# Attention with a two-expert feed-forward gate: from a dense expert stage to token sorting on the chip, expert tiles run between attention's chunks

## The chip, the cores and the metric

The kernel runs on one core of a Trainium2 chip. The metric is the device time of one execution in microseconds (us). Three runs of the kernel before took 1109.58, 1111.69 and 1110.7 us; the median is 1110.7 us. All numbers below come from one profiled execution of that kernel. PE is TensorE (matmul), PEld its weight loads, DVE is VectorE, ACT is ScalarE, POOL is GpSimd, SP is SyncE, which here issues transfers. "Line L875" is line 875 of the kernel named in the sentence; lines of the changed kernel are called so.

## The reference, cut to what matters

There are 4096 tokens of width 256, 8 experts and one attention head of width 256.

```
xn = layernorm(x)
q, k, v = xn Wq^T + bq, xn Wk^T + bk, xn Wv^T + bv
qk = q k^T                                              # 4096 x 4096
theta = 0.5 + 0.2 sigmoid(qk) + 0.15 tanh(qk) + 0.1 relu(qk)
s = (softmax(theta) v) Wo^T + bo
gates = softmax(xn gate_w^T + gate_b)                   # 8 experts
top_gates, top_idx = top_k(gates, 2)
g = silu(sum over the two: top_gates * (xn expert_w[top_idx]^T + expert_b[top_idx]))
out = x + s * g
```

Only two of the eight experts count for a token. The products are made in three passes of fp32r halves (high x high, high x low, low x high), so each product costs three matmuls.

## The kernel before, in words

A tile is 128 tokens, a group two tiles (256 tokens); there are 16 groups. A chunk is four tiles of keys against the 256 queries of one group, 1024 columns on 128 partitions; the eight chunks of one group of queries are a unit, so there are 16 units and 128 chunks. Each engine's program is written out by hand, in its own order, with semaphores between the engines. Nothing schedules it.

The kernel has three stages.

1. **Start.** SP and ACT load the weights and all of `x` (`x_all`). PE folds Wq into Wk and Wo into Wv, DVE computes the layer-norm terms of the first eight tiles, and the expert weights are split into `ew_hi` and `ew_lo`, in SBUF.
2. **Groups** (`body` of each engine, 16 times). For group f: `normalise`, transposes into `ps_x` (L202), values and gate logits (L534), keys (L170), each split into a high and a low half. Queries go to DRAM (`query_scratch`). For group u = f - 1 all eight experts are computed on both tiles: `expert` on PE, 48 matmuls of 512 columns per group, six for a tile and a pair of experts (L560), and `expert` on DVE, which multiplies each expert's output by the token's weight and adds it to `acc` (L729, L731). The weight is zero for the six experts not chosen. `silu` writes the gate to DRAM (`silu_gate_scratch`).
3. **Attention** (the last `ExitStack`). The loop counter s runs over slots. In slot s PE computes the scores of chunk s (24 matmuls, L875) and weighs the values with chunk s - 10 (24 matmuls, L888 to L890). ACT makes the two exponentials of chunk s - 9 (L936, L937) and the two tanh of chunk s (L942, L943). DVE takes the running maximum, adds the terms of chunk s - 1 (L961, L979, L982) and subtracts the maximum from chunk s - 8 (L989). POOL makes the low half of the weights of chunk s - 9 (L1014, two halves) and, in two slots of each unit, finishes a tile (bias, gate, residual: L1020, L1023, L1026). SP loads queries, gates and `x`, and stores the output. The chunks wait in `ring`, ten deep. `th`, which holds the second tanh, has two buffers, so that ACT can fill one while DVE reads the other. The first ten slots have no weighing and the last ten no scores.

A step that the change speaks of waits on: `scores` (PE to ACT), `tanh_done` (ACT to DVE), `a_done` and `b_done` (the two sums of a chunk, DVE), `shifted` (DVE to ACT), `exp_done` (ACT to POOL), `plo_done` (POOL to PE) and `pv_done` (PE to ACT and POOL).

## Time and profile before

| | |
|---|---|
| median of three runs | 1110.7 us |
| the profiled execution | 1110.7 us, its span 1108.9 us (1.8 us lie around it) |
| PE busy | 1015.0 us, 92% of the span |
| DVE busy | 889.4 us, 80% |
| ACT busy | 601.5 us, 54% |
| POOL busy | 515.1 us, 46% |
| granted TensorE clock, mean | 0.982 |
| bytes moved by DMA | 45.82 MB, mean 41 GB/s |

Shares of busy time are averages over the three stages. PE's busy time counts overlapping matmuls once, and the pitch from one matmul to the next is shorter than the duration of one, since they are pipelined. Idle time of an engine that is not the last to be waited for costs nothing.

### The profile page before, as it was taken

The page shows a single profiled execution, that of the slowest core. Times are in us where ns is not written, and L with a number is a line of the kernel's source. Part 1 is how long each engine was busy: PE and PEld are TensorE (multiplying, and loading weights), DVE is VectorE, ACT ScalarE, POOL GpSimd, SP SyncE. Part 2 cuts the span into 40 slices and gives each one's busy share as a digit, 9 for nine tenths or more (in the row PEclk, how much of TensorE's full clock was granted, in tenths as well). Part 3 has the DMA queues.
Part 4 walks back from the last instruction along what each step waited for, and adds up shares of the span by engine and source line. Part 5 has one row for each costly group of instructions (what it writes and reads, how often), then busy time and mean ns, then how long its engine had stood idle before and what let it go on. Part 6 is the DMA issues. An engine that isn't in the chain of part 4 may idle for free.

```text
span 1108.9 us, 18838 instructions
## 1 busy us (share of the span) xinstructions
PE 1015.0 (92%) x7532; PEld 963.1 (87%) x7532; DVE 889.4 (80%) x1327; ACT 601.5 (54%) x728; POOL 515.1 (46%) x404
## 2 busy tenths in 40 slices
PE   5689889889967999999999999999999999999975
PEld 4577777777756999999999999999999999999975
DVE  7676676676749998989898898988989898898970
ACT  3232332323125667667676666766657676666753
POOL 3020000000000657667475665757657475665766
PEclk8889999999989999999999999999999999999999
DMA  8112212111120001010000100001010000100101
GB/s 277 47 39 76 77 39 76 58 58 67 39 67 20 2 20 46 3 49 30 20 30 20 48 18 32 30 20 48 1 49 29 20 30 20 49 29 1 30 1 39
DMA packets 36652, 45.82 MB, mean 41 GB/s; under 512 B 3003, under 2 KB 28116, under 8 KB 36308
## 3 DMA queue, kind: packets, MB, share of 16 engines
q1 hardware_dynamic: 35200, 43.53, 12.1%
q8 instruction: 59, 0.97, 0.4%
q10 hardware_dynamic: 1364, 1.08, 0.3%
q14 instruction: 29, 0.24, 0.1%
HBM read 27.82 MB, written 16.78 MB: 40 GB/s over the span
## 4 chain that ended last, share of the span: by engine, by line
PE 71%; DVE 15%; issue 8%; POOL 3%; ACT 2%; DMA 1%; POOLq 0%; SPq 0%; ACTq 0%; DVEq 0%
PE ps_s L875 24%; PE ps_e L560 15%; PE ps_w L888 9%; PE ps_w L890 8%; PE ps_w L889 8%; DVE th L979 3%; DVE ring L989 2%; PE ps_v L534 2%; POOL p_lo L1014 2%; PE ps_x L170 2%; DVE high L958 2%; DVE acc L731 2%; DVE high L961 1%; DVE key_lo L182 1%; PE ps_x L202 1%
## 5 line engine op out<-in xcount | busy, mean ns | idle before, releaser
L1014 POOL TENSOR_TENSOR p_lo<-ring,p_hi 128x512 fp32r<-128x512 f32 x256 | 388.6, 1540 | 331.3 <-ACT ring L937 331.3
L875 PE MATMUL ps_s<-q_hi,key_hi 128*128 128x256 f32 x1024 | 293.4, 287 | 16.3 <-DVE th L979 8.4
L888 PE MATMUL ps_w<-vals,p_hi 128*128 128x258 f32 x1024 | 291.8, 285 | 16.0 <-ACT att L949 11.3
L875 PE MATMUL ps_s<-q_hi,key_lo 128*128 128x256 f32 x1024 | 290.1, 283 | 0.0
L875 PE MATMUL ps_s<-q_lo,key_hi 128*128 128x256 f32 x1024 | 290.0, 283 | 0.0
L890 PE MATMUL ps_w<-vals,p_lo 128*128 128x258 f32 x1024 | 289.9, 283 | 0.0
L889 PE MATMUL ps_w<-vals,p_hi 128*128 128x256 f32 x1024 | 289.3, 283 | 0.0
L936 ACT ACTIVATE p_hi<-ring 128x1024 fp32r<-128x1024 f32 x128 | 135.9, 1062 | 159.5 <-PE ps_w L890 80.0
L875 PEld LDWEIGHTS ps_s<-q_hi,key_hi 128*128 128x128 f32 x1024 | 196.0, 191 | 18.7 <-issue 9.5
L888 PEld LDWEIGHTS ps_w<-vals,p_hi 128*128 128x128 f32 x1024 | 194.7, 190 | 20.0 <-ACT att L949 14.3
L982 DVE SCALAR_TENSOR_TENSOR ring<-ring,th 128x1024 f32<-128x1024 f32 x128 | 196.6, 1536 | 4.4
L875 PEld LDWEIGHTS ps_s<-q_lo,key_hi 128*128 128x128 f32 x1024 | 196.3, 192 | 0.0
L875 PEld LDWEIGHTS ps_s<-q_hi,key_lo 128*128 128x128 f32 x1024 | 196.2, 192 | 0.0
L890 PEld LDWEIGHTS ps_w<-vals,p_lo 128*128 128x128 f32 x1024 | 194.6, 190 | 0.0
L889 PEld LDWEIGHTS ps_w<-vals,p_hi 128*128 128x128 f32 x1024 | 194.5, 190 | 0.0
L942 ACT ACTIVATE ring<-ps_s 128x1024 f32<-128x1024 f32 x128 | 131.1, 1024 | 84.4 <-PE ps_s L875 84.4
L961 DVE TENSOR_TENSOR high<-ps_s,high 128x1024 f32<-128x1024 f32 x112 | 136.5, 1219 | 42.3 <-ACT th L943 40.8
L989 DVE TENSOR_TENSOR ring<-ring,ps_m 128x1024 f32<-128x1024 f32 x128 | 154.6, 1212 | 13.3 <-PE ps_m L903 13.3
L979 DVE SCALAR_TENSOR_TENSOR th<-ps_s,th 128x1024 f32<-128x1024 f32 x128 | 155.3, 1213 | 0.0
L731 DVE SCALAR_TENSOR_TENSOR acc<-ps_e,wts,acc 128x256 f32<-128x256 f32 x224 | 103.6, 476 | 47.8 <-PE ps_e L560 47.5
L937 ACT ACTIVATE ring<-ring 128x1024 f32<-128x1024 f32 x128 | 133.6, 1044 | 0.0
L943 ACT ACTIVATE th<-ps_s 128x1024 f32<-128x1024 f32 x128 | 130.6, 1020 | 0.0
(152 smaller groups left out, 1169.4 us busy)
## 6 DMA issues: line engine op xcount, KB each, us to landing
x_in<-in_x SPq DMA_DIRECT2D x30, 256.0 KB, 3.0
query_scratch<-qs_hi SPq DMA_DIRECT2D x16, 256.0 KB, 3.2
query_scratch<-qs_lo SPq DMA_DIRECT2D x16, 256.0 KB, 3.3
silu_gate_scratch<-g_sb SPq DMA_DIRECT2D x16, 256.0 KB, 2.2
q_hi<-query_scratch SPq DMA_DIRECT2D x16, 256.0 KB, 2.7
q_lo<-query_scratch SPq DMA_DIRECT2D x16, 256.0 KB, 3.0
g_in<-silu_gate_scratch SPq DMA_DIRECT2D x16, 256.0 KB, 3.1
out_y<-y_out SPq DMA_DIRECT2D x16, 256.0 KB, 2.2
```

The source lines that it names most:

```text
L560: mm = nc.tensor.matmul(ps_e[bank][:], left, right, start=n == 0, stop=n == 3 * KD - 1)
L875: mm = nc.tensor.matmul(ps_s[:, s % 2, bank * BANK + b * GW:bank * BANK + (b + 1) * GW], left, right, start=i == 0, stop=i == 3 * KD - 1)
L888: nc.tensor.matmul(ps_w[:, t, 0:VO], hi, vals[:, tile, 0:VO], start=tile == 0, stop=False)
L889: nc.tensor.matmul(ps_w[:, t, 0:D], hi, vals[:, tile, VO:VW], start=False, stop=False)
L890: mm = nc.tensor.matmul(ps_w[:, t, 0:VO], lo, vals[:, tile, 0:VO], start=False, stop=tile == NT - 1)
L936: nc.scalar.activation(p_hi[:, e % 2], ring[:, e % RING], ACT.Exp, scale=0.1)
L937: nc.scalar.activation(ring[:, e % RING], ring[:, e % RING], ACT.Exp, scale=0.1).then_inc(exp_done, 1)
L961: nc.vector.tensor_tensor(high[:], ps_s[:, s % 2], high[:], ALU.max).then_inc(high_done, 1)
L979: nc.vector.scalar_tensor_tensor(th[:, s % 2], ps_s[:, s % 2], 0.0, th[:, s % 2], ALU.max, ALU.add).then_inc(a_done, 1)
L982: nc.vector.scalar_tensor_tensor(ring[:, s % RING], ring[:, s % RING], 1.5, th[:, s % 2], ALU.mult, ALU.add).then_inc(b_done, 1)
L989: nc.vector.tensor_tensor(row, row, ps_m[:, 0:1, :].broadcast_to([P, KPC, GW]), ALU.subtract).then_inc(shifted, 1)
L1014: nc.gpsimd.tensor_tensor(p_lo[:, e % 2, cols], ring[:, e % RING, cols], p_hi[:, e % 2, cols].bitcast(F32), ALU.subtract).then_inc(plo_don ...
```

## The change

The dense expert stage goes. In its place:

- **Groups.** The stage makes only values, gate logits and keys, with two PSUM buffers each (`ps_x`, `ps_v`, `ps_k`). The normalised tokens go to DRAM (`norm_scratch`), the expert weights are split on POOL, and both halves go to DRAM (`expert_scratch`). SP then fills `sorted_scratch` (71 x 128 rows) with zeros.
- **Ranking**, in the first slots of attention: DVE picks the two best experts of all tokens at once (`choose`), two matmuls and a scan on POOL count how many tokens each expert has before each token, and DVE gives each of the 8192 (token, expert) pairs a row (`place`) in a list sorted by expert, in which each expert starts at a tile of 128 rows. 71 tiles hold any such list.
- **Scatter.** POOL writes the rows of each tile twice into `sorted_scratch` by indirect DMA, 64 in all: 16 ahead of its first `low_part`, then three in each slot.
- **Experts.** From slot 28 to 98 one tile of 128 sorted rows per slot: SP loads the rows and the weights of that tile's expert (its number is read from SBUF), PE makes two transposes, one bias matmul and six matmuls, ACT and DVE make the halves, ACT copies the result and SP stores it in `expert_out_scratch`.
- **Gather.** From slot 101 on one token tile per slot: POOL fetches the two rows of each token by two indirect DMAs; ACT, DVE, ACT and DVE weigh, add, take tanh and multiply; POOL multiplies by the attention output and adds `x` (`finish`) three slots later. Attention's output of the first 14 units waits in DRAM (`attention_scratch`). The bias `bo` is folded into the values.
- `th` has one buffer instead of two, and ACT waits for `b_done` of chunk s - 1 ahead of the second tanh of chunk s.

```diff
+MT = 2 * NT + E - 1
+EARLY_SCATTERS = 16
+SCATTERS_PER_SLOT = 3
+E0 = 28
+M0 = E0 + MT + 2
...
+                    for f in range(NG):
+                        sp.wait_ge(xn_ready, f + 1)
+                        sp.dma_start(rows_of(xn_dram, f * GT, GT), xn[:, f % 2]).then_inc(xn_stored[f % 2], 16)
+                        sp.wait_ge(xt_lo, f + 1)
+                        for part, tile in enumerate((st_hi, st_lo)):
+                            sp.dma_start(q_dram[f, part], tile[:, f % 2].bitcast(F32)).then_inc(q_stored[f % 2], 16)
+                        if f >= NG - len(EW_PARTS):
+                            store_expert_part(f - NG + len(EW_PARTS))
...
+                    sp.wait_ge(pool_const, 9)
+                    for j in range(0, MT, 8):
+                        n = min(8, MT - j)
+                        sp.dma_start(rows_of(xs_dram, j, n), zero[:].rearrange("p (o d) -> p o d", o=1).broadcast_to([P, n, D])
+                                     ).then_inc(zeroed, 16)
...
+                    for f in range(NG):
+                        values_gates(f)
+                        if f + 1 < NG:
+                            xn_transposes(f + 1)
+                        keys(f)
...
+                    scratch_stored(sp)
...
+                    load_queries(0)
+                    load_queries(1)
...
+                    def load_expert(j):
+                        after(sp, xe_ready, j - 1)
+                        sp.dma_start(xg[:, j % 2], xs_dram[j * P:(j + 1) * P, :]).then_inc(x_loaded[j % 2], 16)
+                        e = sp.value_load(expert_of[0:1, j:j + 1], min_val=0, max_val=E - 1)
+                        after(sp, y_ready, j)
+                        sp.dma_start(w_e[:].bitcast(F32), ew_dram[bass.ds(e, 1)].rearrange("o p a k d -> (o p) a k d")).then_inc(w_loaded, 16)
+                        sp.dma_start(b_e[:].bitcast(F32), eb_dram[bass.ds(e, 1)].rearrange("o a d -> (o a) d")).then_inc(w_loaded, 16)
...
+                    def expert_transposes(j):
+                        pe.wait_ge(x_loaded[j % 2], 16 * (j // 2 + 1))
+                        after(pe, y_read, j)
+                        for k in range(KD):
+                            tr = nc.tensor.transpose(ps_e[:, 0, k * P:(k + 1) * P], xg[:, j % 2, k * P:(k + 1) * P], ident[:])
+                        tr.then_inc(xe_ready, 1)
+
+                    def expert(j):
+                        pe.wait_ge(w_loaded, 32 * (j + 1))
+                        pe.wait_ge(xe_low, j + 1)
+                        nc.tensor.matmul(ps_e[:, 1, :], ones_r[:], b_e[:], start=True, stop=False)
+                        n = 1
+                        for k in range(KD):
+                            for left, right in passes(xe_hi[:, k, :], xe_lo[:, k, :], w_e[:, 0, k, :], w_e[:, 1, k, :]):
+                                mm = nc.tensor.matmul(ps_e[:, 1, :], left, right, start=False, stop=n == 3 * KD)
+                                n += 1
+                        mm.then_inc(y_ready, 1)
...
                             nc.scalar.activation(ring[:, s % RING], ps_s[:, s % 2], ACT.Tanh)
-                            nc.scalar.activation(th[:, s % 2], ps_s[:, s % 2], ACT.Tanh, scale=0.5).then_inc(tanh_done, 1)
+                            after(act, b_done, s)
+                            nc.scalar.activation(th[:], ps_s[:, s % 2], ACT.Tanh, scale=0.5).then_inc(tanh_done, 1)
+                        i = s - M0 - 1
+                        if 0 <= i < NT:
+                            act.wait_ge(gathered[i % 2], 32 * (i // 2 + 1))
+                            act.wait_ge(gate_ready, 1)
+                            nc.scalar.activation(yg[:, i % 2, 0], yg[:, i % 2, 0], ACT.Copy, scale=gate[:, 0, i:i + 1]).then_inc(part_ready, 1)
+                        i = s - M0 - 2
+                        if 0 <= i < NT:
+                            act.wait_ge(acc_ready, i + 1)
+                            after(act, g_ready, i)
+                            nc.scalar.activation(tnh[:], yg[:, i % 2, 0], ACT.Tanh).then_inc(tnh_ready, 1)
...
+                    def scatter(n):
+                        i, which = divmod(n, 2)
+                        pool.wait_ge(staged[i % STAGES], 16 * (i // STAGES + 1))
+                        nc.gpsimd.indirect_dma_start(xs_dram, bass.IndirectOffsetOnAxis(place[:, which, i:i + 1], 0),
+                                                     stage[:, i % STAGES], None).then_inc(spread_out[i % STAGES], 16)
+
+                    def gather(i):
+                        after(pool, g_ready, i - 1)
+                        for which in range(2):
+                            nc.gpsimd.indirect_dma_start(yg[:, i % 2, which], None, ys_dram,
+                                                         bass.IndirectOffsetOnAxis(place[:, which, i:i + 1], 0)).then_inc(gathered[i % 2], 16)
...
+                    pool.wait_ge(zeroed, 16 * ((MT + 7) // 8))
+                    for n in range(EARLY_SCATTERS):
+                        scatter(n)
+                    n = EARLY_SCATTERS
+                    for s in range(EXP_LAG, LAST + 1):
                         e = s - EXP_LAG
+                        if e < NCH:
                             low_part(e, 0)
                             low_part(e, 1)
+                        for n in range(n, min(n + SCATTERS_PER_SLOT, SCATTERS)):
+                            scatter(n)
+                            n += 1
...
+                        if 0 <= s - M0 < NT:
+                            gather(s - M0)
+                        for i in range(NT):
+                            if s == finish_slot(i):
+                                finish(i)
```

The order on PE within one expert slot of the changed kernel, after the first half of the scores of chunk 28 (`xg` the sorted rows, `w_e` the weights of the tile's expert):

```order
L721 MATMUL ps_e<-ident,xg 128x128 x2
L680 MATMUL ps_s<-q_hi,key_hi 128x256
L680 MATMUL ps_s<-q_lo,key_hi 128x256
...
L695 MATMUL ps_w<-vals,p_lo 128x258
L727 MATMUL ps_e<-b_e,ones_r 128x256
L731 MATMUL ps_e<-w_e,xe_hi 128x256 x2
L731 MATMUL ps_e<-w_e,xe_lo 128x256
L731 MATMUL ps_e<-w_e,xe_hi 128x256 x2
L731 MATMUL ps_e<-w_e,xe_lo 128x256
L693 MATMUL ps_w<-vals,p_hi 128x258
```

Before, the last matmul of the first half of the weighing is followed at once by the first of the second half (`ps_w` the weighed values), and no other product stands in a slot:

```order
L888 MATMUL ps_w<-vals,p_hi 128x258
L889 MATMUL ps_w<-vals,p_hi 128x256
L890 MATMUL ps_w<-vals,p_lo 128x258
L888 MATMUL ps_w<-vals,p_hi 128x258
L889 MATMUL ps_w<-vals,p_hi 128x256
L890 MATMUL ps_w<-vals,p_lo 128x258
```

Nine matmuls are thus new in each of 71 slots.

POOL before, over one unit of attention (`p_lo` the low half of the weights, then the finish of a tile):

```order
L1014 TENSOR_TENSOR p_lo<-ring,p_hi 128x512 x14
L1020 TENSOR_TENSOR att<-att,o_bias 128x256
L1023 TENSOR_TENSOR att<-att,g_in 128x256
L1026 TENSOR_TENSOR y_out<-att,x_in 128x256
L1014 TENSOR_TENSOR p_lo<-ring,p_hi 128x512 x2
```

POOL after, two slots of scattering (at slot 9) and two of gathering (at slot 105):

```order
L980 DMA sorted_scratch<-stage,place 9088x256 x16
L994 TENSOR_TENSOR p_lo<-ring,p_hi 128x512 x2
L980 DMA sorted_scratch<-stage,place 9088x256 x3
L994 TENSOR_TENSOR p_lo<-ring,p_hi 128x512 x2
L980 DMA sorted_scratch<-stage,place 9088x256 x3
...
L994 TENSOR_TENSOR p_lo<-ring,p_hi 128x512 x2
L986 DMA yg<-expert_out_scratch,place 128x256 x2
L1004 TENSOR_TENSOR xa<-xa,g_ring 128x256
L1006 TENSOR_TENSOR xa<-xa 128x256
L994 TENSOR_TENSOR p_lo<-ring,p_hi 128x512 x2
```

Three indirect transfers follow `p_lo` in 16 slots, and two transfers and two operations follow it in most slots from 101 on.

SP after, at the end of the group stage and the start of attention:

```order
L258 DMA expert_bias_scratch<-eb_hi 8x256
L258 DMA expert_bias_scratch<-eb_lo 8x256
L262 DMA sorted_scratch<-zero 128x8x256 x8
L262 DMA sorted_scratch<-zero 128x7x256
L599 UNCONDITIONAL_BRANCH
L604 DMA q_hi<-query_scratch 128x512
L604 DMA q_lo<-query_scratch 128x512
```

The zeros, 9.3 MB, stand ahead of the first queries on the same queue. Before, the last gate's store and nothing larger stands there.

## Rows read from the trace of the kernel before

**Rows 1.** Busy time by stretch: PE, PEld, DVE, ACT, POOL; clock, DMA share, GB/s
```profile
0.00:23.50 23.50, 11.26 (x48) 9.11 (x48) 16.00 (x53) 8.84 (x13) 6.10 (x12) 0.93 0.96 324
23.50:319.50 296.00, 251.68 (x1287) 209.07 (x1288) 202.91 (x683) 79.20 (x172) 27.91 (x41) 0.96 0.18 60
```

**Rows 2.** The chain that ended last, from 500 to 600 us: start, us, piece
```profile
506.24 0.47 ACT att L949
...
509.88 2.86 PE ps_s L875 x24
...
544.33 0.22 PE ps_m L897 x2
...
553.57 0.48 ACT att L949
```

**Rows 3.** DVE in order of time, from 355 to 363 us
```profile
355.32 0.42 DVE L971 TENSOR_REDUCE high_q<-ps_m 128x2 f32<-128x256 f32 x1
...
357.73 1.22 DVE L958 TENSOR_SCALAR high<-ps_s 128x1024 f32<-128x1024 f32 x1
358.86 1.22 DVE L979 SCALAR_TENSOR_TENSOR th<-ps_s,th 128x1024 f32<-128x1024 f32 x1
360.11 2.18 DVE L982 SCALAR_TENSOR_TENSOR ring<-ring,th 128x1024 f32<-128x1024 f32 x1
362.22 1.21 DVE L989 TENSOR_TENSOR ring<-ring,ps_m 128x1024 f32<-128x1024 f32 x1
```

**Rows 4.** ACT in order of time: the first tanh and the first two exponentials
```profile
322.42 1.03 ACT L942 ACTIVATE ring<-ps_s 128x1024 f32<-128x1024 f32 x1 [10.51 <-PE ps_s L875]
...
357.85 1.06 ACT L936 ACTIVATE p_hi<-ring 128x1024 fp32r<-128x1024 f32 x1 [3.21 <-DVE ring L989]
...
363.46 1.06 ACT L936 ACTIVATE p_hi<-ring 128x1024 fp32r<-128x1024 f32 x1 [1.78 <-DVE ring L989]
```

**Rows 5.** POOL's groups from 420 to 1060 us
```profile
L1014 POOL TENSOR_TENSOR p_lo<-ring,p_hi 128x512 fp32r<-128x512 f32 x218 | 331.0, 1540 | 222.5 <-ACT ring L937 222.5
```

**Rows 6.** The start in order of time: ACT, DVE and the first value matmul
```profile
20.32 0.60 ACT L209 CAST st_hi<-ps_x 128x512 fp32r<-128x512 f32 x1
...
22.82 0.68 DVE L213 TENSOR_TENSOR st_lo<-ps_x,st_hi 128x512 fp32r<-128x512 f32 x1
...
23.55 0.39 PE L534 MATMUL ps_v<-vg_hi,st_hi 128*128 128x264 f32 x1 [1.35 <-DVE st_lo L213]
```

**Rows 7.** DVE's groups up to 322 us: the layer norm's statistics
```profile
L289 DVE BATCH_NORM_STATS2 stats<-x_all 128x6 f32<-128x256 f32 x32 | 11.1, 413 | 5.8 <-DMA x_all<-in_x 5.8
```

**Rows 8.** SP's issue of three loads; DMA issues: KB each, us to landing
```profile
4.98 9.98 SPq L266 DMA_DIRECT2D x_all<-in_x  x3
...
x_all<-in_x SPq DMA_DIRECT2D x3, 1024.0 KB, 15.3
x_all<-in_x ACTq DMA_DIRECT2D x1, 1024.0 KB, 6.6
q_lo<-query_scratch SPq DMA_DIRECT2D x16, 256.0 KB, 3.0
```

**Rows 9.** POOL in order of time: expert split, a contended and a free pair
```profile
13.43 2.35 POOL L282 TENSOR_TENSOR ew_lo<-ew,ew_hi 128x1024 fp32r<-128x1024 f32 x1 [11.69 <-ACT ew_hi L380]
...
359.93 3.52 POOL L1014 TENSOR_TENSOR p_lo<-ring,p_hi 128x512 fp32r<-128x512 f32 x2 [74.07 <-ACT ring L937]
...
1078.03 2.52 POOL L1014 TENSOR_TENSOR p_lo<-ring,p_hi 128x512 fp32r<-128x512 f32 x2
...
1105.63 0.72 POOL L1026 TENSOR_TENSOR y_out<-att,x_in 128x256 f32<-128x256 f32 x1
```

**Rows 10.** SP in order of time: issue of one 256 KB transfer
```profile
313.18 0.37 SPq L837 DMA_DIRECT2D q_hi<-query_scratch  x1
```

**Rows 11.** Around the slots without scores: a late weighing matmul, DVE's last reciprocal
```profile
1061.69 0.28 PE L890 MATMUL ps_w<-vals,p_lo 128*128 128x258 f32 x1
...
1100.62 0.17 DVE L1005 RECIPROCAL rinv<-ps_w 128x2 f32<-128x2 f32 x1 [23.49 <-PE ps_w L890]
```

More of the change, by code:

```diff
@@ L53 @@
 VW = VO + D
+EARLY_TILES = 12
 SIDE = 0.0625
@@ L368, in _, with normalise @@
+                    mm.then_inc(products, 1)
+                    pe.wait_ge(vb_ready, 1)
+                    pe.wait_ge(kb_ready, 1)
+                    for f in range(NG):
[3 more added lines that the diff above has]
+                        keys(f)
                 @block.scalar
                 def _(act):
+                    def normalise(f):
+                        act.wait_ge(shift_ready, 1 if f < TPP // GT else 2 if f < 2 * TPP // GT else 3)
+                        after(act, xt_ready, f - 1)
+                        after(act, xn_stored[f % 2], 16 * (f // 2))
+                        for t in range(GT):
+                            tile = f * GT + t
+                            last = nc.scalar.activation(xn[:, f % 2, t, :], x_all[:, tile, :], ACT.Identity,
+                                                        scale=rstd[:, tile:tile + 1], bias=shift[:, tile:tile + 1])
+                        last.then_inc(xn_ready, 1)
@@ new lines, in _ @@
+                    dve.wait_ge(vb_steps, 2)
+                    nc.vector.tensor_tensor(v_bias[low, :], ps_o[low, 0:VG], v_bias[low, :].bitcast(F32), ALU.subtract).then_inc(vb_ready, 1)
+                    dve.wait_ge(products, 5)
+                    nc.vector.tensor_tensor(k_bias[:], k_bias[:], ps_c[:, 8:12:2], ALU.add).then_inc(kb_ready, 1)
+                    dve.wait_ge(kb_ready, 1)
+                    for f in range(NG):
+                        if f < XPARTS - 1:
+                            statistics(dve, f + 1)
+                        if f + 1 < NG:
+                            xn_low(f + 1)
+                        value_low(f)
+                        key_low(f)
```

1100 lines of the change are left out of this document (515 added, 585 removed).

## The prediction

> **What bounds the kernel now.** I read the busy time by stretch first, because the change replaces one stretch and thins another. The group stage, from 23.5 to 319.5 us, takes 296 us and PE is busy for 252 of them [rows 1]; most of that is the dense experts, 768 matmuls of 512 columns (L560). Then the chain of waits: in attention one unit of eight chunks ends 47.3 us after the one before (506.24 to 553.57) [rows 2], so a slot takes 5.92 us. The same chain gives the cause: 24 matmuls follow each other in 2.86 us, 0.12 each [rows 2], and the 48 of a slot make 5.76. DVE, read in order of time, is close behind: maximum, first sum, second sum and shift start 1.13, 1.25 and 2.11 us after one another [rows 3], and a slot paced by DVE is 5.61 us (357.85 to 363.46 on ACT) [rows 4]. Its L982, which reads two SBUF tiles, takes 2.18 us beside POOL and some 1.2 alone. POOL spends 2 x 1.54 = 3.1 us of a slot on `p_lo` and otherwise waits for ACT [rows 5]. So there are 2.8 us of room on POOL and almost none on PE or DVE. The change takes work from PE in the group stage and puts less of it into attention, but gives POOL a new kind of work there.
>
> **Start and groups.** The first value matmul of the groups now starts at 23.55 us [rows 6]. Ahead of it come new small steps (a bias product with `minus`, three copies into `v_bias`, the correction of `k_bias`), between 1.5 and 6 us; I take 4, so 27.5. A group is then 12 + 14 matmuls and 4 transposes at 0.12 us, 3.6 us of PE. Its chain is longer: values 1.7, transposes 0.6, ACT's high half 0.60, DVE's low half 0.68 [rows 6], and handovers, 3.85 us; the keys fit beside ACT and DVE. Sixteen groups are 62 us. DVE's statistics of 24 tiles now stand ahead of the low halves, 24 x 11.1/32 = 8 us [rows 7], of which I put 7 on the path. The matmuls end near 97 us.
>
> The stores end later. SP stores 0.75 MB a group, and 4 MB of expert halves behind the last four groups: 7 MB from about 80 us on. Three loads of 1 MB took SP 9.98 us to issue, 3.3 us per MB [rows 8], and the first 23.5 us ran at 324 GB/s [rows 1]. At that rate all lies in DRAM near 105 us. POOL's splits, at most 2 x 2.35 us for a part [rows 9], keep up. Then 8.9 MB of zeros go out ahead of the first queries on SP's queue. That later transfers stand behind earlier ones is in the trace: the `x_all` loads behind the expert weights took 15.3 us to land, ACT's own of the same size 6.6 [rows 8]. So the zeros cost 8.9 x 3.3 = 30 us, and the queries land at about 136 us. PE is cold by then, as before: its first 24 matmuls took 5.3 us up to the first tanh at 322.42 [rows 4]. The first tanh is at 141 instead of 322: **-181 us**. DVE's choice of experts for all tokens, some 14 operations of 256 columns at 0.42 us [rows 3] with handovers, 7 us, runs while the zeros go out; without that cover it costs 7.
>
> **Slots 0 to 8.** They took 357.85 - 322.42 = 35.4 us [rows 4], 3.94 each, bound by DVE. With one `th` buffer the second tanh waits for the second sum, and behind it on ACT stands all of the next slot: maximum 1.13, sums 1.25 and 1.2, tanh 1.03, handovers 0.15 make 4.75 [rows 3, 4], **+7**. About 20 small DVE operations (gates, bases, places, tile map) at 0.35 on average are **+7**. In steady slots the same loop, 4.75, is shorter than PE's 5.76 and costs nothing. The rows of the sorted list are known 29 us after the first tanh; 16 scatters are then just done when slot 9 wants POOL, 52 us after it.
>
> **What one indirect transfer costs POOL.** This decides the sum, and no row shows one. From below it is SP's issue of a 256 KB transfer, 0.37 us [rows 10]; from above POOL's longest operation, 2.35 [rows 9]. The issue must at least go through 128 row numbers and push what SP pushes: the nearest rows are a POOL operation on 128x256, 0.72 [rows 9], and the 0.37, and I take their sum, 1.1, as 1.15 with its wait. The Trainium skill ("DMA: Bandwidth & Descriptors", Latency and other measured facts) gives about 1 us for such an issue by software; by that estimate the sum would be 17 us lower, and no row here shows it.
>
> **Scatters, slots 9 to 24.** POOL: 3.1 + 3 x 1.15 + 0.2 = 6.7 us, against a slot of 5.61 [rows 4]. PE waits for `plo_done`, 16 x 1.1 = **+17**.
>
> **Experts, slots 28 to 98.** PE gets two transposes, 0.22 [rows 2], and seven matmuls at 0.12, 1.06 us; 71 x 1.06 = **+75**. ACT's two copies and DVE's low half (about 0.45 each) fit: DVE 5.6 + 0.45 against 6.98. The weights of the next tile are loaded only when this tile's matmuls have ended, and are wanted 1.43 + 2.87 + 0.22 + 1.43 = 5.95 us later. 512 KB lie between 256 KB, 3.0 us, and 1024 KB, 6.6 [rows 8], so 4.2, and 1 for the two issues: 0.7 to spare. This is tight.
>
> **Gathers, slots 101 to 127.** POOL: `p_lo` 3.1, two transfers 2.3, multiply and add 2 x 0.72 [rows 9] and 0.35 of contention: 7.2 us. Behind each `gather`, which waits for DVE's last operation of the slot, stand `finish` and the next `p_lo`, for which PE waits a slot later. The other loop (tanh, weigh, add, multiply, maximum, sums) is 6.1 to 7.1 us by the same rows, just below. 27 x (7.2 - 5.92) = **+35**. In slots 128 to 132 POOL needs 6.7, in 133 to 135 4.1, in two more the old 3.8: 53 us for what took 38.6 (about 1062 to 1100.6) [rows 11]: **+15**. The bias addition is gone from the end, 2 x 0.8 with its handover [rows 9]: **-2**.
>
> **Sum.** -181 + 14 + 17 + 75 + 35 + 15 - 2 = -27 on the span of 1108.9: 1082. With the 1.8 us around it 1084; the profiled execution took 1110.7, which is also the median.
>
> **The bounds.** At 0.37 us a transfer the scatters are free, the gather slots go at the other loop's 6.6 (+18) and the end at +5: -71, 1040. At 2.35 the scatters are +76 and the first 16 another 15 late, the gathers +99, the end +27: +123, 1234. Between 1.15 and there each 0.1 us on a transfer is 11 us (48 + 54 + 10 transfers on the path), so the change stops paying at 1.15 + 27/112 = 1.39. The zeros' rate is known only for loads: at 200 GB/s they and the stores before would be 23 us later. The small steps of the start give 2 us either way.
>
> **Rival 1, POOL's transfers cost 1.7 us: slower.** The same sum with 0.55 us more on 112 transfers, +62, and 4 for the first sixteen: 1148. For it: DVE and POOL hinder each other wherever both read SBUF, L982 2.18 against 1.2 and `p_lo` 3.52 against 2.52 for a pair [rows 3, 9], and the gather slots add two more DVE operations with two SBUF inputs. Against: POOL has those operations a quarter of the time at most. The Trainium skill says the same of the issue itself ("SBUF — State Buffer", SBUF: two separate sides: a POOL transfer's descriptors wait while DVE holds the shared port). The slowed rows agree for operations; by that rule an issue that meets L982 costs up to 1.2 us more, which is this rival.
>
> **Rival 2, the zeros do not hold up the queries: faster still.** If queries pass them, attention starts at 108 us and the sum is 28 to 30 us less: 1054. For it: attention's loads in the trace move little and land in 3.0 us [rows 8]. Against: the 15.3 us of the queued loads.
>
> **Rival 3, the expert weights come late.** If 512 KB take 5.5 us, each expert slot is 0.55 longer, +39: 1123.
>
> **The numbers.** I give my sum 0.50, rival 1 0.25, rival 2 0.17, rival 3 0.08. The sum's own range is 1055 to 1115. A difference under 0.2%, 2.2 us, can't be told from none. Faster: nearly all of the sum's half, rival 2 and a little of 3, 0.67; within 0.2% 0.05; slower 0.28. The range for 8 in 10 is 1040 to 1140: it takes in rival 2 and the lower bound of a transfer, and rival 1 up to about 1.6 us.
>
> **What the profile after would show.** The first tanh near 141 us, and PE waiting before it for a query load; 5.9 us slots replaced by about 7.0 from slot 28 to 98 with PE at full pitch (a wait for `w_e` there is rival 3); PE waiting for `p_lo` in slots 9 to 24 and from 101 on, with POOL full (its issue rows give the price; above 1.4 us is rival 1). I am wrong if the start lies 20 us off, or if the gather slots are paced by ACT and DVE instead of POOL.

## The result, and the profile after

The changed kernel takes 1171.15 us (median of four runs, 1169.95 to 1172.03), the kernel before 1111.2 in the same comparison (four runs): a ratio of 1.0543, 95% interval 1.053 to 1.0556. The forecast was 1084, with a range of 1040 to 1140. It was wrong, in size and in sign.

The profiled execution took 1170.98 us with a span of 1168.8. I cut both spans at the same places: the first tanh, and the starts of ACT's exponentials, of which that of chunk e stands in slot e + 9.

| stretch | before, us | after, us | difference | forecast |
|---|---|---|---|---|
| up to the first tanh | 322.4 | 143.1 | -179.3 | -181 |
| slots 0 to 8 | 35.4 | 44.1 | +8.7 | +14 |
| slots 9 to 24 (late scatters) | 95.0 | 110.8 | +15.8 | +17 |
| slots 25 to 27 | 15.6 | 18.5 | +2.9 | 0 |
| slots 28 to 98 (experts) | 420.9 | 560.5 | **+139.6** | +75 |
| slots 99, 100 | 10.9 | 11.5 | +0.6 | 0 |
| slots 101 to 127 (gathers) | 159.3 | 213.9 | **+54.6** | +35 |
| the rest | 49.4 | 66.5 | +17.1 | +13 |
| sum | 1108.9 | 1168.8 | +59.9 | -27 |

Two rows hold 84 of the 87 us that were missed. The busy time by stretch of the changed kernel, with the columns of [rows 1] (the stretches are slots 0 to 8, 9 to 24, 28 to 98, 101 to 127 and the rest):

```profile
143.09:187.20 44.11, 30.24 (x221) 28.16 (x220) 36.69 (x50) 19.24 (x21) 21.91 (x23) 0.96 0.19 63
187.20:298.00 110.80, 94.62 (x758) 91.34 (x756) 105.98 (x74) 65.65 (x66) 97.87 (x80) 1.00 0.28 93
316.50:877.00 560.50, 529.32 (x4065) 509.90 (x4064) 390.18 (x403) 331.42 (x445) 198.08 (x143) 0.96 0.35 112
888.40:1102.30 213.90, 170.51 (x1308) 161.31 (x1306) 196.79 (x173) 126.59 (x165) 178.12 (x151) 0.98 0.27 82
1102.30:1168.80 66.50, 42.53 (x244) 40.44 (x244) 29.81 (x32) 24.42 (x36) 51.95 (x50) 0.76 0.22 68
```

The busiest engine changes from stretch to stretch: DVE in the first, DVE and POOL in the second (106 and 98 of 111 us), PE in the third, DVE in the fourth (197 of 214 us). In the third the granted clock is 0.96, where attention before had 1.00.

**The start.** The first tanh of the changed kernel on ACT, which answers to [rows 4], and the first score matmul on PE, which waits for the first queries as forecast (the first exponential starts at 187.22):

```profile
137.85 0.55 PE L680 MATMUL ps_s<-q_hi,key_hi 128*128 128x256 f32 x1 [34.31 <-DMA q_lo<-query_scratch]
...
143.09 1.02 ACT L789 ACTIVATE ring<-ps_s 128x1024 f32<-128x1024 f32 x1 [38.68 <-PE ps_s L680]
```

**The expert slots.** One expert product inside a unit of the changed kernel, PE in order of time (start, us, and behind x how many instructions follow each other):

```profile
454.34 0.28 PE L695 MATMUL ps_w<-vals,p_lo 128*128 128x258 f32 x1
454.55 0.38 PE L727 MATMUL ps_e<-b_e,ones_r 2*128 2x256 f32 x1
454.86 0.51 PE L731 MATMUL ps_e<-w_e,xe_hi 128*128 128x256 f32 x2
455.20 0.29 PE L731 MATMUL ps_e<-w_e,xe_lo 128*128 128x256 f32 x1
...
455.68 0.28 PE L693 MATMUL ps_w<-vals,p_hi 128*128 128x258 f32 x1
```

At the usual pitch every start lies 0.12 us behind the last. The bias product (two rows) starts 0.21 behind its forerunner, its follower 0.31 behind it, and the next pair takes 0.34 instead of 0.24. Counted from 0.12 us behind the last weighing matmul, seven matmuls take 1.22 us (454.46 to 455.68) instead of 0.84. Slots inside a unit are 7.18 us apart. Before they were 5.74 apart, and with the forecast's 1.06 that would be 6.80.

At the first slot of each unit PE waits in the middle of the slot. PE's waits in slots 28 to 98 (total us, times, longest), then DVE in order of time at one boundary, then PE as it goes on, and the busy time of the stretch around it, all of the changed kernel:

```profile
PE ps_e L727 <- DVE xe_lo L924: 31.2, 10, 3.1
```

```profile
541.59 0.42 DVE L834 TENSOR_REDUCE high_q<-ps_m 128x2 f32<-128x256 f32 x1 [4.38 <-PE ps_m L702]
...
543.25 1.22 DVE L851 TENSOR_TENSOR ring<-ring,ps_m 128x1024 f32<-128x1024 f32 x1 [0.91 <-PE ps_m L708]
544.38 1.22 DVE L821 TENSOR_SCALAR high<-ps_s 128x1024 f32<-128x1024 f32 x1
545.52 1.21 DVE L842 SCALAR_TENSOR_TENSOR th<-ps_s,th 128x1024 f32<-128x1024 f32 x1
546.77 2.17 DVE L844 SCALAR_TENSOR_TENSOR ring<-ring,th 128x1024 f32<-128x1024 f32 x1
548.86 0.41 DVE L924 TENSOR_TENSOR xe_lo<-ps_e,xe_hi 128x256 fp32r<-128x256 f32 x1
```

```profile
549.41 0.55 PE L727 MATMUL ps_e<-b_e,ones_r 2*128 2x256 f32 x1 [3.13 <-DVE xe_lo L924]
...
551.34 0.42 PE L693 MATMUL ps_w<-vals,p_hi 128*128 128x258 f32 x1
551.55 0.41 PE L694 MATMUL ps_w<-vals,p_hi 128*128 128x256 f32 x1
```

```profile
548.00:556.00 8.00, 6.59 (x31) 6.39 (x32) 4.24 (x6) 3.04 (x5) 2.06 (x1) 0.57 0.27 84
```

DVE waits 4.38 us for PE's maxima of the finished unit, which PE makes at the end of its slot, and has four large operations (shift, maximum and the two sums, 5.6 us from the first start to the start of `xe_lo`) queued behind that wait before the small `xe_lo` (0.41 us) that PE wants in the middle of the next slot. PE waits 3.13 us. Then its matmuls start 0.21 apart instead of 0.12: the granted clock of the stretch is 0.57, so mostly 1.2 GHz; it is 1.00 in the 10 us ahead of the stretch and in the 10 us behind it. A unit takes 62.5 or 63.7 us, eight slots of 7.18 only 57.4. (Of the ten waits one stands in slot 28, at the start of the stretch; the other nine stand at unit boundaries.)

**The gather slots.** PE's longest waits in slots 101 to 127, and DVE's and POOL's groups in them (times done | busy us, mean ns | idle before):

```profile
PE ps_w L693 <- POOL p_lo L994: 20.9, 20, 1.4
PE ps_s L680 <- DVE th L842: 15.8, 19, 0.9
```

```profile
L945 DVE SCALAR_TENSOR_TENSOR yg<-yg,gate 128x256 f32<-128x256 f32 x26 | 31.9, 1228 | 12.3 <-ACT yg L796 12.3
L951 DVE SCALAR_TENSOR_TENSOR g_ring<-zero,yg 128x256 f32<-128x256 f32 x24 | 29.7, 1238 | 0.0
...
L986 POOL DMA_INDIRECT yg<-expert_out_scratch,place x52 | 50.6, 972 | 30.6 <-DVE g_ring L951 22.4 <-issue 8.1
L1004 POOL TENSOR_TENSOR xa<-xa,g_ring 128x256 f32<-128x256 f32 x23 | 38.3, 1667 | 0.5
```

Two DVE operations of 256 columns take as long, each, as one of 1024. Both read two SBUF tiles, but that alone is not the price: where POOL does nothing beside them the same operations are short. DVE in one slot without POOL's work, then POOL and DVE in the next, of the changed kernel:

```profile
915.37 0.48 DVE L945 SCALAR_TENSOR_TENSOR yg<-yg,gate 128x256 f32<-128x256 f32 x1
...
921.60 2.70 POOL L994 TENSOR_TENSOR p_lo<-ring,p_hi 128x512 fp32r<-128x512 f32 x2
...
921.71 1.43 DVE L945 SCALAR_TENSOR_TENSOR yg<-yg,gate 128x256 f32<-128x256 f32 x1 [0.28 <-ACT yg L796]
923.06 1.52 DVE L951 SCALAR_TENSOR_TENSOR g_ring<-zero,yg 128x256 f32<-128x256 f32 x1
```

Beside `p_lo` each takes about 1.0 us more. That is also what the second sum of 1024 columns takes more in [rows 3]: 2.18 us against 1.23 alone. Two waits, on POOL and on DVE, share PE's loss.

### The profile page after: what moved, and what is told of

Its sections match the earlier page's. It is cut to its first block, busy times and chain, and to the rows that moved or that the text cites. A ratio compares the mean times of both kernels' runs of the same rounds, so it can differ in the third digit from the quotient of the medians.

```text
span 1168.8 us, 19344 instructions
## 1 busy us (share of the span) xinstructions
PE 988.3 (85%) x7387; PEld 939.2 (80%) x7387; DVE 847.6 (73%) x916; ACT 636.9 (54%) x853; POOL 593.5 (51%) x532
## 4 chain that ended last, share of the span: by engine, by line
PE 53%; DVE 18%; issue 11%; POOL 7%; DMA 3%; SPq 3%; ACT 3%; ACTq 0%; POOLq 0%; DVEq 0%
PE ps_s L680 18%; PE ps_w L693 7%; PE ps_w L695 7%; PE ps_w L694 7%; PE ps_e L731 6%; POOL sorted_scratch L980 4%; DVE th L842 4%; DVE g_ring L951 3%; DVE ring L844 3%; DVE high L824 3%; POOL p_lo L994 2%; DMA yg<-expert_out_scratch,place 2%; PE ps_e L727 2%; PE ps_v L324 2%; SPq L262 2%
## 5 line engine op out<-in xcount | busy, mean ns | idle before, releaser
L994 POOL TENSOR_TENSOR p_lo<-ring,p_hi 128x512 fp32r<-128x512 f32 x256 | 349.9, 1388 | 378.4 <-ACT ring L773 377.9
L680 PE MATMUL ps_s<-q_hi,key_hi 128*128 128x256 f32 x1024 | 303.6, 297 | 64.1 <-DMA q_lo<-query_scratch 34.3
L693 PE MATMUL ps_w<-vals,p_hi 128*128 128x258 f32 x1024 | 304.0, 297 | 56.2 <-POOL p_lo L994 52.5
L694 PE MATMUL ps_w<-vals,p_hi 128*128 128x256 f32 x1024 | 298.1, 291 | 0.0
L695 PE MATMUL ps_w<-vals,p_lo 128*128 128x258 f32 x1024 | 297.9, 291 | 0.0
L693 PEld LDWEIGHTS ps_w<-vals,p_hi 128*128 128x128 f32 x1024 | 204.0, 199 | 65.4 <-POOL p_lo L994 56.6
L680 PEld LDWEIGHTS ps_s<-q_hi,key_hi 128*128 128x128 f32 x1024 | 199.2, 195 | 70.4 <-issue 39.3
L844 DVE SCALAR_TENSOR_TENSOR ring<-ring,th 128x1024 f32<-128x1024 f32 x128 | 206.8, 1616 | 4.4
L694 PEld LDWEIGHTS ps_w<-vals,p_hi 128*128 128x128 f32 x1024 | 204.1, 199 | 0.0
L695 PEld LDWEIGHTS ps_w<-vals,p_lo 128*128 128x128 f32 x1024 | 203.8, 199 | 0.0
L980 POOL DMA_INDIRECT sorted_scratch<-stage,place x64 | 76.4, 1194 | 20.3 <-issue 13.0
## 6 DMA issues: line engine op xcount, KB each, us to landing
sorted_scratch<-zero SPq DMA_DIRECT2D x8, 1024.0 KB, 10.9
```

The costliest lines, as they stand in the source:

```text
L680: mm = nc.tensor.matmul(ps_s[:, s % 2, bank * BANK + b * GW:bank * BANK + (b + 1) * GW], left, right, start=i == 0, stop=i == 3 * KD - 1)
L693: nc.tensor.matmul(ps_w[:, t, 0:VO], hi, vals[:, tile, 0:VO], start=tile == 0, stop=False)
L694: nc.tensor.matmul(ps_w[:, t, 0:D], hi, vals[:, tile, VO:VW], start=False, stop=False)
L695: mm = nc.tensor.matmul(ps_w[:, t, 0:VO], lo, vals[:, tile, 0:VO], start=False, stop=tile == NT - 1)
L844: nc.vector.scalar_tensor_tensor(ring[:, s % RING], ring[:, s % RING], 1.5, th[:], ALU.mult, ALU.add).then_inc(b_done, 1)
L994: nc.gpsimd.tensor_tensor(p_lo[:, e % 2, cols], ring[:, e % RING, cols], p_hi[:, e % 2, cols].bitcast(F32), ALU.subtract).then_inc(plo_don ...
```

## The experiments

The theory after the first reading had four parts: the start's stall is SP issuing zeros; the expert slots lose time in the bias product and, separately, in DVE's order at the unit boundary; the gather slots lose theirs to DVE's operands. Each was tested by an edit of the changed kernel that is aimed at that cause; where an edit changes something beside it, that is said. Times are medians, and differences are against the changed kernel's 1171.15 us unless said otherwise; the kernel before took 1110.5 to 1111.8 us beside these runs.

**The low half first.**

```diff
+                        if 0 <= j < MT and s % CPU == 1:           # ACT, ahead of the exponentials
+                            expert_high(j)
...
+                        if 0 <= s - E0 < MT and s % CPU == 1:      # DVE, ahead of maximum()
+                            expert_low(s - E0)
```

> Edit: in the first slot of each unit of eight (s % 8 == 1) ACT makes xe_hi ahead of its exponentials and DVE makes xe_lo ahead of the maximum of the chunk before; all other slots are as in the changed kernel. Theory (the order of DVE's work at the unit boundary): there DVE waits 4.4 us for PE's maxima over the partitions, then does spread, shift, maximum and two sums, and only then xe_lo, for which PE has waited 3.1 us; PE then runs at half clock for some 5 us, 2.2 us lost. With the low half first both go: 9 boundaries x 5.3 us = -48 us at most, I expect -45, 1126 us, units of 58 us instead of 63.2, PE's wait for xe_lo near 0 and the granted clock near 1.00 right behind the boundary. Rival (the wait only changes its name): DVE still waits for the maxima and shift still comes 4.4 us late, so the exponentials and p_lo of the next chunk are late and PE waits for them instead; then -10 us or less, 1160 us.

Measured: 1132.42 us, -38.7. Slots 28 to 98 fell from 560.5 to 523.3, a unit is 58.6 us, every one alike. The busy time of slots 28 to 98 of this kernel (the clock stands behind the five engines):

```profile
318.23:841.55 523.32, 515.55 (x4064) 494.92 (x4063) 386.07 (x402) 330.43 (x445) 198.37 (x142) 0.99 0.38 120
```

DVE's 4.4 us wait for the maxima is still there (39.5 us in nine, as before), and costs nothing now; so the rival falls. PE's wait for `xe_lo` went from 31.2 to 7.2 us: 0.47 at each boundary, and the 3.1 of slot 28, which the edit does not reach. The clock went from 0.96 to 0.99. The theory stands, 6 us short of its number: 4.1 us a boundary, not 5.

**Queries ahead of the zeros.**

```diff
-                    (nine zero fills, end of the group stage)
...
                     load_queries(0)
                     load_queries(1)
+                    (nine zero fills)
```

> Edit: the loads of the first two groups of queries stand ahead of the nine zero fills on SP's queue instead of behind them. Theory (the start's stall is SP issuing the zeros, 21.6 us from 106.2 to 127.8, and the queries behind them): first tanh near 117 instead of 143.1 us, and what is saved at the start stays saved, because the scatters are wanted only from slot 9 on: -24 us, 1147 us. Rival (the zeros were free cover: DVE's choice of experts and POOL's scan ran under them, and the scatters wait for the zeros): the first tanh comes early but slots 0 to 8 grow by as much, POOL's first scatters hold its first p_lo, and the total falls by less than 8 us, above 1163 us.

Measured: 1147.36 us, -23.8; first tanh at 118.29. The rival falls: slots 0 to 8 took 44.2 us as before. SP's issues in order of time, first of the changed kernel, then of this one:

```profile
106.17 21.61 SPq L262 DMA_DIRECT2D sorted_scratch<-zero  x9
128.10 2.20 SPq L604 DMA_DIRECT2D q_hi<-query_scratch  x1
```

```profile
109.51 0.36 SPq L599 DMA_DIRECT2D q_hi<-query_scratch  x1
...
111.61 21.97 SPq L640 DMA_DIRECT2D sorted_scratch<-zero  x9
```

PE starts 24.8 us earlier (113.07 instead of 137.85). The zeros cost more than their issue: the queries had landed 9.8 us after their first issue behind the zeros, and 3.6 us after it ahead of them. POOL's first scatter, which waits for the zeros, starts 26.3 us behind the first tanh in both kernels, released by DVE's `place`; so the zeros, now issued until 133.6 us, hold nothing back.

**The gather's sums in PSUM.**

```diff
-  activation(yg[:, i % 2, 0], yg[:, i % 2, 0], Copy, scale=gate[:, 0, i:i + 1])
+  activation(ps_e[:, i % 2, :], yg[:, i % 2, 0], Copy, scale=gate[:, 0, i:i + 1])
-  scalar_tensor_tensor(yg[:, i % 2, 0], yg[:, i % 2, 1], gate[:, 1, i:i + 1], yg[:, i % 2, 0], ...)
+  scalar_tensor_tensor(ps_e[:, i % 2, :], yg[:, i % 2, 1], gate[:, 1, i:i + 1], ps_e[:, i % 2, :], ...)
```

> Edit: in the gather slots the weighted row of the first expert and the sum of both stand in ps_e (PSUM, free by then) instead of yg (SBUF), so that DVE's two operations of the gather (the sum and the multiplication by 1 + tanh) read one SBUF tile and one PSUM tile; ACT makes the tanh ahead of the weighing, so that no two engines touch the bank at once. Theory (DVE is what fills the 8.1 us of these slots, and its two operations of 256 columns take 1.24 us each only because both inputs are in SBUF, beside POOL's work and its indirect transfers): each falls to about 0.45 us, the slot to 7.2 us, slots 101 to 127 by 24 us and the end by 4, 1143 us. Rival (the slot is POOL's: 2.7 for p_lo, 2.2 for the two transfers, 2.5 for the two operations are 7.4 us without any wait): DVE's operations get shorter, the slot stays at 7.7 or more, and the total falls by less than 12 us, above 1159 us.

The edit also puts ACT's tanh ahead of its weighing; what that order alone is worth was not run. Measured: 1146.18 us, -25.0, where 28 were expected and the rival had less than 12. Slots 101 to 127 fell from 213.9 to 192.0. The same groups in this kernel:

```profile
L945 DVE SCALAR_TENSOR_TENSOR ps_e<-yg,gate,ps_e 128x256 f32<-128x256 f32 x25 | 12.2, 488 | 31.9 <-ACT ps_e L801 31.9
L951 DVE SCALAR_TENSOR_TENSOR g_ring<-zero,ps_e 128x256 f32<-128x256 f32 x24 | 10.0, 415 | 0.0
...
L1004 POOL TENSOR_TENSOR xa<-xa,g_ring 128x256 f32<-128x256 f32 x23 | 23.3, 1014 | 0.4
```

Both operations fall to 0.40 and 0.34 of what they took, and POOL's multiplication with them from 1667 to 1014 ns; its transfers rose from 972 to 1135 ns. DVE now waits instead of being waited for; PE's only large wait left is POOL's `p_lo`, 22.0 us.

**No bias product.**

```diff
-                        nc.tensor.matmul(ps_e[:, 1, :], ones_r[:], b_e[:], start=True, stop=False)
```

> Edit: the expert's bias matmul (L727, two rows by 128x256) is left out, so the expert outputs lack their bias. Theory (in the expert slots PE is the bound and each of its instructions counts in full; this matmul takes 0.31 us to the next one, not 0.12): 71 x 0.31 = -22 us, 1149 us, interior slots 6.87 instead of 7.18 us. Rival (the slot is paced by the chain through DVE and ACT, PE's idle time moves with it): under 8 us, above 1163 us.

Measured: 1134.93 us, -36.2 (two runs, 7.4 us apart), more than theory or rival had. The slot inside a unit is 6.67 us: 0.51 less, not 0.31. The time to the next start had left out what the product costs ahead of it and behind it. So PE is the bound, and the price was too low.

**The bias product with 128 rows.**

```diff
-        ones_r = sb("ones_r", [2, P], F32R)
+        ones_r = sb("ones_r", [P, P], F32R)
-                b_e = sb("b_e", [2, D], F32R, experts)
+                b_e = sb("b_e", [P, D], F32R, experts)      # zeroed once, rows 0 and 1 loaded
```

> Edit: the expert's bias product is made with 128 rows instead of 2: ones_r and b_e have 128 partitions, b_e is set to zero once and only its first two rows are loaded; the product is the same. Leaving this matmul out took 0.50 us out of every expert slot (7.18 to 6.67), not the 0.31 to the next start. Theory (a matmul with operands of 2 rows among ones of 128 rows is what costs: 0.09 ahead of it, 0.31 itself, 0.10 behind it): with 128 rows it costs the usual 0.12, the slot is 6.80 us, 71 x 0.38 = -27 us, 1144 us. Rival (the price is that of the first product into the bank or of operands just loaded, whatever the rows): no change, above 1166 us.

Measured: 1132.07 us, -39.1, where 27 were expected. PE in one slot of this kernel:

```profile
433.17 0.28 PE L697 MATMUL ps_w<-vals,p_lo 128*128 128x258 f32 x1
433.29 0.28 PE L729 MATMUL ps_e<-b_e,ones_r 128*128 128x256 f32 x1
433.41 0.40 PE L733 MATMUL ps_e<-w_e,xe_hi 128*128 128x256 f32 x2
```

The same product in the same place, with 64 times the rows, costs 0.12 us instead of 0.50; the slot is 6.80 us. So the rival falls. That is 27 us of the 39. Slots 28 to 98 fell by 34.6: the other 8 come at the boundaries. PE waits there as long as before (31.2 us in ten waits in both kernels), but the granted clock behind the waits is higher. In the 6 us behind each of the nine boundary waits it was 0.50 or 0.52 four times and 0.72 or 0.73 five times in the changed kernel; here it was 0.72 five times and 1.00 four times, as in this stretch:

```profile
477.80:483.80 6.00, 6.00 (x50) 6.00 (x51) 4.41 (x5) 4.21 (x8) 1.10 (x2) 1.00 0.54 174
```

Why it stays up behind some waits of 3.1 us and falls behind others is not shown. The last 4 us of the total lie between executions of this kernel: the profiled one took 1135.77 us, 35.2 less than the changed kernel's, and the median is 3.7 below it.

The Trainium skill gives a rule ("TensorEngine Tiling (Array Packing)", Key Properties): a change of the tiling mode drains TensorE. The gaps on both sides of the two-row product fit it; that two rows are such a mode is not shown here. Another place ("TensorE: Matmul & The Clock Gate", Why this matters for your kernels) gives a single matmul of 32 rows the same time as one of 128. No run here has 32 rows; a product of 2 rows between matmuls of 128 costs 0.50 us here against 0.12, and for such a place the measurement decides.

**The four together** (no edit of its own).

> Edit: the four edits together: xe_lo first at the unit boundary, queries ahead of the zeros, the gather's sums in PSUM, the bias product with 128 rows. Theory (four separate places, their gains add): -39 -24 -25 and the -27 expected of the bias rows = -115, 1056 us, 0.95 of the kernel before. Rival (they cover one another: with PE's time shortened the expert slots meet DVE's and ACT's chain, and the weights of the next expert come late): no more than -90, above 1081 us.

Measured: 1058.56 us (five runs, 1056.66 to 1061.88), -112.6, a ratio to the kernel before of 0.954, 95% interval 0.9524 to 0.9555. The four gains alone add up to 127 us. Of the 14 that are missing 11.5 lie in slots 28 to 98: the low half first and the 128-row bias product had each eased the boundary. The rival's limit of 90 is passed.

**No late scatters.**

```diff
-                        for n in range(n, min(n + SCATTERS_PER_SLOT, SCATTERS)):
-                            scatter(n)
```

> Edit: only the first 16 of the 64 scatters are made, so most sorted rows stay zero; nothing else changes. Theory (POOL is full in slots 9 to 24: 2.5 for p_lo and three transfers of 1.27 with their gaps, the first of them 1.8 where it meets DVE's second sum): these slots fall from 7.02 to 5.6 or 5.75 us, and DVE's second sum from 2.94 to about 2.2 us; 16 x 1.3 = -21 us, 1150 us. Rival (DVE's slowed sum paces these slots and PE's work behind takes the gain back in slots 25 to 28): less than 8 us, above 1163 us.

Measured: 1152.06 us, -19.1 (two runs, 4.5 us apart). Slots 9 to 24 took 96.6 us instead of 110.8, slots 25 to 27 16.0 instead of 18.5; DVE's second sum took 2.14 us inside a unit instead of 3.54. POOL, then DVE, in the changed kernel, one slot in order of time:

```profile
205.85 2.51 POOL L994 TENSOR_TENSOR p_lo<-ring,p_hi 128x512 fp32r<-128x512 f32 x2
208.53 1.78 POOL L980 DMA_INDIRECT sorted_scratch<-stage,place  x1 [0.17 <-issue]
210.62 0.96 POOL L980 DMA_INDIRECT sorted_scratch<-stage,place  x1 [0.30 <-PE ps_w L695]
211.88 0.96 POOL L980 DMA_INDIRECT sorted_scratch<-stage,place  x1 [0.30 <-issue]
212.87 1.27 POOL L994 TENSOR_TENSOR p_lo<-ring,p_hi 128x512 fp32r<-128x512 f32 x1
```

```profile
205.92 3.53 DVE L844 SCALAR_TENSOR_TENSOR ring<-ring,th 128x1024 f32<-128x1024 f32 x1
209.38 1.21 DVE L851 TENSOR_TENSOR ring<-ring,ps_m 128x1024 f32<-128x1024 f32 x1
210.55 1.23 DVE L824 TENSOR_TENSOR high<-ps_s,high 128x1024 f32<-128x1024 f32 x1
211.69 1.22 DVE L842 SCALAR_TENSOR_TENSOR th<-ps_s,th 128x1024 f32<-128x1024 f32 x1
```

POOL's pieces (`p_lo` 2.51, three transfers and their gaps 4.51) make the 7.02 us of the slot, with no room left: POOL is full, as forecast. But DVE, whose next second sum starts at 212.94, is full as well, and the forecast had it at 5.6. Each lengthens the other: the second sum starts 0.07 us after `p_lo` does and ends 1.1 us after it, and the transfer that meets the sum takes 1.78 us instead of 0.96. Leaving the scatters out gives both their time back, so which of the two paces the slot is not shown.

**Plain gathers.**

```diff
-                            nc.gpsimd.indirect_dma_start(yg[:, i % 2, which], None, ys_dram, ...)
+                            sp.dma_start(yg[:, i % 2, which], ys_dram[(i + which) * P:(i + which + 1) * P, :])
```

> Edit: on top of the gather's sums in PSUM (1146 us), the two gathers of a slot are plain loads of 128 rows from SP instead of indirect transfers from POOL, so the rows gathered are not the right ones. Theory (with DVE relieved POOL is the bound of the gather slots, and its two indirect transfers cost 2 x 1.2 us with their gaps): the slot falls from 7.2 to about 6.0 us, 27 x 1.2 = -32 and the end -6, 1108 us. Rival (the loop load, weigh, sum, tanh, multiply between ACT and DVE takes as long): less than 10 us, above 1136 us.

Measured: 1124.16 us, -22.0 against the gather's sums in PSUM alone. Slots 101 to 127 took 179.6 us instead of 192.0, interior slots 6.1. So POOL's transfers do pace them, but they give back 12 us there and 10 behind, not 38: the slot at each unit boundary takes 10.3 to 11.1 us without them (8.5 to 9.7 with), and DVE, at 5.9 us of work a slot (159.95 / 27), stands right behind POOL.

**The kernel before with one buffer for `th`.**

```diff
-                th = sb("th", [P, 2, CH], F32, ph)
+                th = sb("th", [P, CH], F32, ph)
...
+                            after(act, b_done, s)
```

> Edit, in the kernel before: th has one buffer instead of two, and ACT waits for b_done of chunk s - 1 ahead of the second tanh of chunk s, as the changed kernel does. Theory (only the slots without weighing feel it, where DVE and ACT pace the slot; in steady slots PE's 5.76 us cover the loop): slots 0 to 8 take 42 to 44 us instead of 35.4, the rest stays, 1118 us. Rival (the loop tanh, sums, tanh stands in the way at every unit boundary too, where DVE is late anyway): 16 boundaries x 1 us more, 1134 us.

Measured: 1117.72 us, +7.2. Slots 0 to 8 took 42.2 us instead of 35.4; slots 28 to 98 were 420.9 us in both. Of the +8.7 of these slots in the changed kernel 6.8 are the one buffer. The rival (the loop costs at every boundary) falls.

**Three of the four, with the start as it was.**

> Edit: three of the four edits together (xe_lo first at the unit boundary, the gather's sums in PSUM, the bias product with 128 rows); the start is as in the changed kernel, zeros ahead of the queries. Theory (the forecast's error is these three omissions and nothing else): expert slots near 500 us and gather slots near 192, the total 1083 us, which is the forecast's sum. Rival (the start's 24 us and these overlap): above 1090 us.

The low half first, the gather's sums in PSUM and the bias product with 128 rows; the zeros stay ahead of the queries. Measured: 1084.91 us (1084.26 to 1086.05), ratio 0.9767, interval 0.9752 to 0.9782. Stretch by stretch against before: first tanh -179.6, slots 0 to 8 +8.1, 9 to 24 +16.8, 25 to 27 +2.9, experts +80.4, 99 and 100 +0.6, gathers +32.0, the rest +13.2. The sum is -25.6 us; the forecast had -27. Some 3 of the +80.4 are slots 28 and 29 (9.4 and 7.5 us), where PE still waits 3.05 us for the first `xe_lo`.

**A fifth edit**, on top of the four: the bias product of the values, 33 rows, with 128 (the added ones zero).

```diff
-                v_bias = sb("v_bias", [BIAS_ROWS, VG], F32R, ph)
-                ones_v = sb("ones_v", [BIAS_ROWS, P], F32R, ph)
+                v_bias = sb("v_bias", [P, VG], F32R, ph)
+                ones_v = sb("ones_v", [P, P], F32R, ph)
```

> Edit: the four edits and a fifth of the same kind in the group stage: v_bias and ones_v, the operands of the bias product ahead of the values (33 rows), have 128 rows, the added ones zero. Theory (it costs 0.50 us instead of 0.12 there too, 0.09 ahead, 0.33, 0.10 behind, 32 times, and PE's order is what bounds the group): a group falls from 4.50 to 3.75 us, 32 x 0.38 = -12 us, first tanh near 102 instead of 114.4 us, 1046 us. Rival (the stores of the groups and of the expert weights set the end of the stage, not PE): the groups get shorter and the queries come no earlier; under 4 us, above 1055 us.

Measured: 1050.91 us (five runs, 1049.69 to 1051.55), ratio 0.9461, interval 0.9448 to 0.9474; 7.7 us less than without it. PE at the second bias product of a group, first of the changed kernel, then of this one:

```profile
60.09 0.28 PE L324 MATMUL ps_v<-vg_hi,st_lo 128*128 128x264 f32 x1
60.30 0.38 PE L319 MATMUL ps_v<-v_bias,ones_v 33*128 33x264 f32 x1
60.62 0.39 PE L324 MATMUL ps_v<-vg_hi,st_hi 128*128 128x264 f32 x1
```

```profile
55.62 0.28 PE L314 MATMUL ps_v<-v_bias,ones_v 128*128 128x264 f32 x1
55.74 0.28 PE L319 MATMUL ps_v<-vg_hi,st_hi 128*128 128x264 f32 x1
```

A group fell from 4.50 to about 3.92 us, where I had expected 3.75. Of the 16 x 0.58 = 9 us the first tanh shows 4.7 (109.7 against 114.4): PE's wait for the first queries grew from 8.6 to 10.8 us, because SP's stores of the last four groups, 5 us apart, now set the end of the stage. The rival is half right.

## Why the prediction was wrong

By its own steps:

- **The start, -181, was right (-179.3), and its inner terms were not: part of that is luck.** The group was put at 3.85 us and took 4.50, because two bias products of 33 rows were counted at 0.12 and cost 0.50; with the rows filled up it took 3.92. PE's last matmul of the stage started at 103.3 us instead of near 97. SP's stores covered this, as they were forecast to: the zeros were first issued at 106.2, forecast 105. The zeros were put at 30 us and took 21.6 to issue, 2.4 us for each MB that the loads took 3.3 for. Against these 8 us stand 10 between the end of that issue and PE's start at 137.85, for which the forecast had nothing. That zeros hold the queries back was right; rival 2 is false.
- **Slots 0 to 8, +14, came out at +8.7.** The one buffer was +7 and is 6.8. The small operations were put at 7 and cost about 2.
- **One indirect transfer, 1.15 us with its wait: right for the gathers, too low for the scatters.** Two gathers take 2.24 us of POOL from the first start to the last end. Three late scatters take 4.51 of a slot, gaps included: 1.50 each. That is nearer to rival 1's 1.7 than to 1.15 and above the break-even of 1.39; over both kinds it is about 1.3, below it. Slots 9 to 24 were +17 and are +15.8 all the same, because `p_lo` took 2.51 us of a slot and not 3.1: luck, to that extent. Rival 1 (1148 on record; its own terms add up to 1150) is false as a price of all transfers, but what it builds on, DVE and POOL in each other's way, is in the rows: the transfer that meets the second sum pays 0.8 us, where up to 1.2 was put.
- **Experts, +75: the step that failed, at +139.6.** It says "seven matmuls at 0.12" and "ACT's two copies and DVE's low half fit". The first was 0.38 us short per slot: 27 us. The second compared the sum of DVE's work with the slot, and never asked where in DVE's order the low half stands; it named what is queued behind a waiting instruction for POOL alone. Moving DVE's operation (and ACT's high half with it) gave 37.2 us of these slots back, part of it as clock: "PE at full pitch" was 0.96. With both edits the slots take 501.3 us, and the term is +80.4. Rival 3 (late weights) is false; the trace shows no wait of PE for `w_e`.
- **Gathers, +35, came out at +54.6.** POOL's 7.2 us was nearly right: its pieces make some 7.5 us of such a slot, and with DVE relieved the stretch is +32.0. The failed step is "the other loop is 6.1 to 7.1 us, just below". Measured, DVE's turn in these slots is about 8.1 us inside a unit, with the two new operations at 1.23 us each on average; at 0.45 each, their time without POOL, it would be 6.5. [rows 3] show what POOL adds to such an operation, 2.18 against 1.2 us; carried over as 1 us for each it would have given some 1.4 us each, near what the rows beside `p_lo` show. The sign named for being wrong, gather slots paced by ACT and DVE, came true in part: PE waits for both.
- **The rest, +13, was +17.1;** +13.2 once DVE is relieved.

So 64.6 + 19.6 us of the 87 lie in two stretches, each with an engine that "fits", and the three edits take 59.2 and 22.6 of them back. The run with three edits ends at 1084.9 us, 0.9 from the forecast. That it comes so near is in part luck: its terms are +8.1 where +14 was forecast, +2.9 where nothing was, +80.4 for 75 and +32.0 for 35. Its range was too narrow: its ends came from the price of a transfer and from rival 2, and no rival stood for a fault in PE's own slot. Of my chances, 0.28 for slower was the side that came true, though by none of the rivals. Rival 1 comes nearest: it names the two DVE operations of the gather slots, and looks for their price on POOL's transfers instead of on DVE.

The kernel before had a hint that I did not read, in PE's order of time near the start (the granted clock from 10 to 24 us is 0.88, so it proves little): two products of one row and 256 columns took 0.85 us.

```profile
21.35 0.85 PE L366 MATMUL ps_o<-bo_sb,ones 1*128 1x256 f32 x2
```

## What to carry to other kernels

A sum of work that is smaller than the slot does not say that an engine fits: put the new instruction into its engine's order, look for the longest wait ahead of it, and compare its time with the moment at which the consumer wants it. Here one 0.41 us operation behind a 4.4 us wait cost 37 us over nine unit boundaries. Without it, the row-poor product and the SBUF operands, a change that had lost 5% wins 2%, and 5% with two edits more. Count a matmul by its neighbours too: here a product of 2 or 33 rows between full ones cost four times a full one, and filling its operands with zero rows was cheaper than using only those that are needed. Where an operation reads two SBUF tiles while POOL works, take from a row of such an operation what POOL adds to it (here about 1 us at 256 columns and at 1024), not the ratio, and put one operand in PSUM where there is room.

## What the hardware showed that I had not expected

- A matmul with 2 or 33 rows among ones of 128 rows: 0.09 us ahead of it, 0.31 to 0.33 itself, 0.10 behind it. Together 0.50, against 0.12 with 128 rows. The kernel before has products with 96 rows at the usual 284 ns.
- After a wait of 3.1 us PE ran for some 6 us at 1.2 GHz (granted 0.50 from 549.4 to 555.4 us), but not after every such wait: with the bias product of 128 rows four of nine left the clock at 1.00. Waits of 0.5 us left it at 1.00 throughout.
- A 128x256 DVE operation with two SBUF inputs: 0.42 to 0.48 us with POOL idle, 1.43 and 1.52 beside `p_lo`, 1.23 on average; 0.42 to 0.49 with one input in PSUM, whatever POOL did. POOL's own operation fell from 1.67 to 1.01 us when DVE's changed.
- DVE's second sum takes 3.54 us inside a unit with scatters, 2.14 without and 1.23 with POOL idle, and the scatter that meets it 1.78 us instead of 0.96. The Trainium skill ("SBUF — State Buffer", SBUF: two separate sides) says that such a DVE operation and a POOL operation that reads SBUF hold their shared port in turn, each for a whole instruction; this case shows both sides paying.
- Indirect transfers of 128 rows of 1 KB occupy POOL for 0.96 us undisturbed, and two in a row start 1.27 us apart.
